# One transfer for x and the context, K's first weight piece in two halves, new load order and step counts

### What is the reference?

```python
x = x + tanh(g_xattn) * cross_attention(layernorm(x), ctx)   # per core: x 128 x 512, ctx 128 x 512
#   Q: 32 heads of 128, K and V: 8 heads of 128, causal mask, softmax, then Wd (512 x 4096)
n = layernorm(x)
g = n @ dequant_nf4(gate_q, gate_absmax).T                   # 1792 x 512, 4-bit codes held as int32
u = n @ dequant_nf4(up_q, up_absmax).T
x = x + tanh(g_ffn) * (silu(g) * u) @ dequant_nf4(down_q, down_absmax).T
```

### What does the change do?

x (with the two gates) and the transposed context become one array, brought by one transfer of 513 KB into one tile, and every reader waits on one semaphore. K's first piece comes as two halves of 512 KB with rows of 4 KB, as all others do. `LOADS` and both tables of step counts are new.

```diff
@@ -104,11 +104,9 @@
         DVE_STEPS.insert(DVE_STEPS.index((CHUNK_PART.index(part), "scale")), (part, "spread"))
 
 
-ACT_COUNTS = (0, 4, 0, 0, 0, 4, 0, 0, 2, 0, 2, 1, 0, 3, 3, 1, 3, 0, 1, 2, 2, 0, 3, 3,
-    1, 3, 0, 3, 3, 0, 0, 3, 2, 0, 1, 2, 2, 4, 0, 3, 0, 5, 4, 2, 4, 1, 2, 3,
-    2)
-DVE_COUNTS = (0, 0, 0, 2, 1, 1, 3, 2, 2, 5, 4, 4, 2, 6, 2, 8, 2, 3, 2, 1, 0, 0, 0, 4,
-    2, 0, 6, 6, 6, 4, 8)
+ACT_COUNTS = (2, 0, 2, 0, 0, 4, 0, 0, 1, 2, 1, 1, 0, 2, 5, 3, 0, 0, 3, 0, 2, 0, 3, 3, 2, 0, 0, 3, 3, 1, 0, 4, 1,
+    0, 1, 2, 2, 4, 0, 3, 0, 5, 7, 0, 4, 2, 5, 0)
+DVE_COUNTS = (0, 0, 1, 1, 1, 1, 5, 0, 2, 5, 4, 4, 4, 3, 6, 3, 6, 1, 1, 0, 0, 0, 2, 4, 1, 5, 1, 8, 6, 3)
 
 
 def shares(counts, steps):
@@ -122,10 +120,10 @@
 
 
 
-LOADS = "xtpcppppppscpppccppppcpcpppsppcppcppcppppcppcpppcpcpppcpppcccccscc"
-
-
-def build(nc, x, ctx_t, weights, ff_q, gate_scales, up_scales, down_scales, out):
+LOADS = "xpcpppppspcpppcppcppcpppcpppscpppcppcppppcpcpppcppcppcpppcscccccc"
+
+
+def build(nc, x_ctx, weights, ff_q, gate_scales, up_scales, down_scales, out):
     with ExitStack() as stack:
         def sb(name, shape, dt=F32, on=None):
             return (on or stack).enter_context(nc.sbuf_tensor(name, shape, dt))
@@ -145,7 +143,10 @@
         held, bent = ([sb(f"{n}{i}", [P, CHUNK]) for i in range(2)] for n in ("held", "bent"))
         warm = sb("warm", [P, 1])
 
-        xs = sb("xs", [P, D + 2])
+
+        tokens = sb("tokens", [P, D + 2 + KT * S])
+        xs = tokens[:, 0:D + 2]
+        ctx = tokens[:, D + 2:D + 2 + KT * S].rearrange("p (k s) -> p k s", k=KT)
         xn = sb("xn", [P, D])
         xn_t = sb("xn_t", [P, KT, P])
         ident = sb("ident", [P, P])
@@ -156,7 +157,6 @@
         eps_var, rstd, minus_half = sb("eps_var", [P, 1]), sb("rstd", [P, 1]), sb("minus_half", [P, 1])
         
 
-        ctx = sb("ctx", [P, KT, S])
         k_t = sb("k_t", [P, NG, S])
         v = sb("v", [P, NG, P])
         q_t = [sb(f"q_t{i}", [P, NE, S]) for i in range(2)]
@@ -175,8 +175,7 @@
         h_t = sb("h_t", [P, MT, P], F32, ffn)
         ffn.close()
 
-        x_in, ctx_in, out_done = sem("x_in"), sem("ctx_in"), [sem(f"out_done{half}") for half in range(2)]
-        block_in = [sem(f"block_in{e}") for e in range(NE)]
+        tokens_in, out_done = sem("tokens_in"), [sem(f"out_done{half}") for half in range(2)]
         piece_in = [[sem(f"piece_in{i}_{half}") for half in range(2)] for i in range(RING)]
         q_in, absmax_in = [sem(f"q_in{c}") for c in range(CHUNKS)], [sem(f"absmax_in{i}") for i in range(len(SCALE_PARTS))]
         ident_zero, ident_done = sem("ident_zero"), sem("ident_done")
@@ -222,12 +221,6 @@
         @block.sync
         def _(sp):
             def load_half_piece(n, half):
-                if n == 0:
-
-                    for e in (2 * half, 2 * half + 1):
-                        cols = slice((e - 2 * half) * D, (e - 2 * half + 1) * D)
-                        sp.dma_start(piece[0][:, e, :], weights[0][half][:, cols]).then_inc(block_in[e], 16)
-                    return
                 if n >= RING and half == 0:
                     sp.wait_ge(piece_used, n - RING + 1)
                 sp.dma_start(flat(piece[n % RING][:, HALVES[half], :]), weights[n][half][:, 0:PIECE // 2]
@@ -251,16 +244,14 @@
 
             half_pieces, chunks, groups = iter(range(2 * len(PIECES))), iter(range(CHUNKS)), iter(range(len(SCALE_PARTS)))
             for what in LOADS:
-                if what == "t":
-                    sp.dma_start(flat(ctx[:, :, :]), ctx_t[:, 0:KT * S]).then_inc(ctx_in, 16)
-                elif what == "p":
+                if what == "p":
                     load_half_piece(*divmod(next(half_pieces), 2))
                 elif what == "c":
                     load_chunk(next(chunks))
                 elif what == "s":
                     load_absmax(next(groups))
                 else:
-                    sp.dma_start(xs[:, :], x[:, 0:D + 2]).then_inc(x_in, 16)
+                    sp.dma_start(tokens[:, :], x_ctx[:, 0:D + 2 + KT * S]).then_inc(tokens_in, 16)
             for half, cols in enumerate(LEFT_RIGHT):
                 sp.wait_ge(sum_done, 1 + half)
                 sp.dma_start(out[:, cols], xs[:, cols]).then_inc(out_done[half], 16)
@@ -378,7 +369,7 @@
             proj_copy(("k", 0))
             fill()
             proj_copy(("q", 0))
-            act.wait_ge(x_in, 16)
+            act.wait_ge(tokens_in, 16)
             nc.scalar.activation(gate[:, :], xs[:, D:D + 2], ACT.Tanh).then_inc(gate_done, 1)
             for s in range(SLOTS):
                 if s == 1:
@@ -488,7 +479,7 @@
                     dequantise(c, part)
 
             fill()
-            dve.wait_ge(x_in, 16)
+            dve.wait_ge(tokens_in, 16)
             nc.vector.bn_stats(stats[:, :], xs[:, 0:D]).then_inc(stats_done, 1)
             dve.wait_ge(stats_done, 1)
             nc.vector.bn_aggr(mv[:, :], stats[:, :]).then_inc(mv_done, 1)
@@ -556,7 +547,7 @@
 
             def piece_wait(n, half):
 
-                pe.wait_ge(piece_in[n % RING][half], 16 * (n // RING + (n % RING != 0)))
+                pe.wait_ge(piece_in[n % RING][half], 16 * (n // RING + 1))
 
             def project(what, between=None):
 
@@ -576,9 +567,7 @@
                     for e in range(NE):
                         if e == NE // 2 and between is not None:
                             scores(between)
-                        if i == 0:
-                            pe.wait_ge(block_in[e], 16)
-                        elif e % 2 == 0:
+                        if e % 2 == 0:
                             piece_wait(i, e // 2)
                         if (i, e) == (0, TURN_AT):
                             xn_turn(y_ps, slice(0, KT), 2)
@@ -659,7 +648,7 @@
             pe.wait_ge(ident_done, 1)
             keep_busy(y2_ps, WARM_UP)
 
-            pe.wait_ge(ctx_in, 16)
+            pe.wait_ge(tokens_in, 16)
             project(("k", 0))
             pe.wait_ge(xn_t_done, 1)
             project(("q", 0))
@@ -762,8 +751,8 @@
     shared = lay_out(**{n: np.asarray(w) for n, w in weights.items()})
     gates = np.broadcast_to(np.concatenate([np.asarray(g_xattn), np.asarray(g_ffn)]), (S, 2))
     shared = {n: np.ascontiguousarray(a) for n, a in shared.items()}
-    maps = [{"x": padded(np.concatenate([x[b][:, MODEL_ORDER], gates], axis=1)),
-             "ctx_t": padded(ctx[b].T.reshape(P, KT * S)), **shared} for b in range(CORES)]
+    maps = [{"x_ctx": padded(np.concatenate([x[b][:, MODEL_ORDER], gates, ctx[b].T.reshape(P, KT * S)], axis=1)), **shared}
+            for b in range(CORES)]
 
     nc = bacc.Bacc("TRN2", target_bir_lowering=False, num_devices=1)
     args = {n: nc.dram_tensor(n, a.shape, mybir.dt.from_np(a.dtype), kind="ExternalInput").ap() for n, a in maps[0].items()}
```

### What did one profiled run look like?

The page is one execution under the profiler, slowest core; times in us unless marked ns, Lnnn a source line. Parts: engine busy times, 40 slices in busy tenths (PEclk is TensorE's granted clock), DMA queues, the critical chain, the costliest instruction groups (busy, mean ns, idle before and its releaser), DMA issues.

```text
span 143.4 us, 2055 instructions; the slowest of 8 cores (141.7 to 143.4 us)
## 1 busy us (share of the span) xinstructions
PE 135.0 (94%) x674; PEld 92.8 (65%) x674; DVE 112.9 (79%) x191; ACT 114.5 (80%) x191; POOL 5.7 (4%) x13
## 2 busy tenths in 40 slices
PE   5767999999999999999999999999999999999990
PEld 5667997788759958855957846447644454774450
DVE  0413008897979999999969979899997999999952
ACT  4048118999999978999999999998499989999300
POOL 8400000000000000000000000000200000000000
PEclk9996999999999999999999999999999999999999
DMA  4999999999999999999999999999940000000002
GB/s 131 217 293 322 327 339 327 323 359 344 336 338 315 337 300 327 346 321 348 322 338 314 350 345 327 337 321 334 307 171 9 0 0 0 0 0 0 0 0 73
DMA packets 9833, 34.05 MB, mean 237 GB/s; under 512 B 1104, under 2 KB 1360, under 8 KB 9688
## 3 DMA queue, kind: packets, MB, share of 16 engines
q1 hardware_dynamic: 9824, 33.94, 72.9%
HBM read 33.67 MB, written 0.26 MB: 237 GB/s over the span
## 4 chain that ended last, share of the span: by engine, by line
PE 81%; ACT 7%; DMA 6%; SPq 1%; issue 1%; DVE 1%; DVEq 0%
PE bank L586 21%; PE bank L643 17%; PE bank L619 17%; PE bank L705 8%; DMA piece<-weights 6%; PE bank L596 5%; PE bank L611 4%; PE bank L632 2%; PE bank L573 2%; ACT prob L337 2%; PE bank L604 2%; ACT bent L313 2%; ACT line L313 1%; PE bank L651 1%; PE bank L657 1%
## 5 line engine op out<-in xcount | busy, mean ns | idle before, releaser
L429 DVE SCALAR_TENSOR_TENSOR line<-line,held 128x1024 f32<-128x1024 f32 x21 | 25.7, 1223 | 7.1 <-ACT held L313 6.7
L586 PE MATMUL bank<-xn_t,piece 128*128 128x128 f32 x256 | 29.9, 275 | 0.0
L586 PEld LDWEIGHTS bank<-xn_t,piece 128*128 128x128 f32 x256 | 29.3, 192 | 0.5 <-issue 0.5
L619 PE MATMUL bank<-piece,o_t 128*128 128x512 f32 x56 | 26.3, 592 | 0.0
L446 DVE SCALAR_TENSOR_TENSOR ff_w<-line,absmax 128x1024 f32<-128x1024 f32 x21 | 25.6, 1219 | 0.2
L433 DVE SCALAR_TENSOR_TENSOR line<-line,bent 128x1024 f32<-128x1024 f32 x21 | 25.6, 1218 | 0.0
L643 PE MATMUL bank<-ff_w,xn_t 128*128 128x512 f32 (+1 forms) x64 | 24.6, 540 | 0.0
L313 ACT ACTIVATE held<-held 128x1024 f32<-128x1024 f32 x21 | 22.2, 1059 | 1.0 <-DVE held L425 1.0
L313 ACT ACTIVATE bent<-ff_w 128x1024 f32<-128x1024 int32 x21 | 22.2, 1059 | 0.6 <-DMA ff_w<-ff_q 0.6
L313 ACT ACTIVATE line<-ff_w 128x1024 f32<-128x1024 int32 x21 | 22.2, 1059 | 0.0
L313 ACT ACTIVATE bent<-bent 128x1024 f32<-128x1024 f32 x21 | 22.2, 1058 | 0.0
(11 more groups left out here) (58 smaller groups left out, 116.2 us busy)
## 6 DMA issues: line engine op xcount, KB each, us to landing
piece<-weights SPq DMA_DIRECT2D x38, 512.0 KB, 12.1
ff_w<-ff_q SPq DMA_DIRECT2D x21, 512.0 KB, 13.3
piece<-weights SPq DMA_DIRECT2D x4, 256.0 KB, 7.0
absmax<-down_scales SPq DMA_DIRECT2D x1, 1024.0 KB, 21.2
xs<-x SPq DMA_DIRECT2D x1, 257.0 KB, 3.3
ctx<-ctx_t SPq DMA_DIRECT2D x1, 256.0 KB, 3.8
out<-xs SPq DMA_DIRECT2D x1, 192.0 KB, 1.9
absmax<-up_scales SPq DMA_DIRECT2D x2, 40.0 KB
```

The costliest lines, as they stand in the source:

```text
L429: nc.vector.scalar_tensor_tensor(total, total, CEILING, held[c % 2][:, :], ALU.min, ALU.add).then_inc(summed, 1)
L586: mm = nc.tensor.matmul(bank[:, e * P:(e + 1) * P], w[:, e, k * P:(k + 1) * P], tokens[:, k, :], start=(k == 0), stop=(k == KT - 1))
L619: mm = nc.tensor.matmul(y_ps[:, :], o_t[g % 2][:, e, :], piece[i % RING][:, e, :], start=(g == 0 and e == 0), stop=(g == NG - 2 and e == N ...
```

### How long did it take before?

| | |
|---|---|
| time, median of 3 runs | 145.21 us (144.84 to 145.24) |
| profiled execution, span of the slowest core (core 4) | 143.4 us |
| spans of the eight cores | 141.7 to 143.4 us |
| core 0, core 4: span, mean granted TensorE clock | 141.7 us, 1.000; 143.4 us, 0.988 |
| TensorE, ScalarE, VectorE busy on core 4 | 135.0, 114.5, 112.9 us |
| DMA | 34.05 MB, 237 GB/s over the span |
| 256 KB blocks of K: issue to landing | 7.0 us, median of 4 |

### What was predicted before the run?

TensorE was taken to bound the kernel, through Q's start. Wider rows (1.4 us) plus clock (0.5 us) gave 1.9 us off; about a tenth coming back left 1.8 us, so 143.4 us, range 142.1 to 145.3.

### What happened to the run time?

About level: a run takes 0.4% more time than it did.

The changed kernel takes 145.86 us (median of 22 runs) against 145.19 us for the kernel before (22 runs, taken beside them): ratio 1.004, 95% interval 1.002 to 1.006. It is slower by about 0.6 us. Executions in which one die ran at a clearly lower granted clock than the other are left out of every ratio.

What follows compares the result with a forecast made beforehand.

Steps and rivals of the forecast that it cites:

- TensorE sets the end, so the span is Q's start plus a fixed stretch: Whole span: TensorE waits only 0.3 us from Q's first to last matmul, so only the first 15 us can shorten it.
- a tenth of a microsecond: End of the span: last chunk ready at 137.7 us, barely ahead of its matmuls; about this much of the gain lost.
- The strongest way to slower: New counts put two conversion steps of 1.06 us ahead of a copy TensorE needs; near 145.9 us; slower overall 0.17.
- Rows of 4 KB bring 327 GB/s where narrow rows bring 228, 1.4 us: Early loads: the 1 MB left after 4 us takes 3.2 us instead of 4.6 us, 1.4 us less.
- The clock loss may go, 0.5 us: K's last two blocks on core 4: half clock costs 1.6 us; a third of it, 0.5 us, counted as gained.

### Why was the prediction wrong?

The forecast was 143.4 us (142.1 to 145.3), 1.8 us faster; measured were 145.86 us against 145.19 us, 0.4% slower (interval of the ratio 1.002 to 1.006). The main cause of the outcome is the new load order with its step tables: put alone into the kernel before, they made it slower, ratio 1.005 (1.002 to 1.008), 0.67 us on the mean span of a core. Taken back out of the changed kernel, with filler matmuls in both, they freed 0.63 us again. The new transfers alone gave a ratio of 0.997 (0.994 to 1.000), 0.50 us less on the mean span, with the interval just reaching no change. The two multiply to 1.002, the lower end of the interval of the whole. They were measured on other chips than the result, and what fills the rest is not shown.

**"TensorE sets the end, so the span is Q's start plus a fixed stretch": this step failed.** TensorE was busy nearly all the way in the kernel before, but VectorE finished the last chunk of weights only half a microsecond before it was needed, and more idle time on VectorE than that becomes a wait of TensorE. The forecast saw that the chunk was barely ahead and charged a tenth of a microsecond. With the new tables VectorE waits 5.6 to 5.7 us instead of mostly 4.3 us for ScalarE's parts of the conversion, the last chunk comes 0.7 us later after Q's start on the mean, and TensorE waits 0.5 us for it on all eight cores. A wait of 0.3 us for the copy of q_t (the projected Q), on every core before, is gone, so the stretch from Q's start to the end grew by only 0.2 us in these two traces (128.5 to 128.7 us). On chips on which the loads landed later it was 0.7 to 1.1 us longer with the new order and tables than without (130.0 against 129.0 us, 129.8 against 129.1 us). There VectorE also waited up to 1.8 us for the second group of scales, which the new order issues 3.7 us later, on six of eight cores. The strongest way to slower that the forecast named, conversion steps ahead of a copy that TensorE needs, is near to this: the copy of p_t (the transposed softmax weights) was late by 0.6 to 0.8 us on three cores with the tables alone. But it is not where the loss is common to all cores, and that its 145.9 us is almost the measured time is luck: only part of that cost was there, and most of the gain was missing as well.

**"Rows of 4 KB bring 327 GB/s where narrow rows bring 228, 1.4 us": this term was far too large.** From 4 to 8 us the mean over eight cores rose from 224 to 246 GB/s, and from 197 to 224 GB/s between two kernels with the new tables and old transfers, and with the old tables and new transfers, on one chip; from 8 to 12 us it was 306 and 307 GB/s. The rate is low early with wide rows too. Summed to 12 us the core got 0.13 MB more (8.4 + 22.1 + 1.2 GB/s, each over 4 us), which at 307 GB/s is 0.4 us; that agrees with the 0.5 us that the transfers alone took off the span, and with Q's mean start of 13.39 us instead of 13.92 us. The same step is not seen in every execution: in the trace of the new transfers alone, on another chip, Q started at 14.64 us on the mean, of which 0.4 us went to a lost clock. The forecast took two stretches that differ in many things and laid the difference to the row width. The Trainium skill, page "DMA: Bandwidth & Descriptors", section "Specifications", puts the smallest transfer for line rate at 512 B; by that, rows of 2 KB were not slow to begin with, and the trace agrees better with it than with the forecast.

**"The clock loss may go, 0.5 us": the direction was wrong.** With the new transfers more cores, not fewer, lost clock at the start: 44% against 20% on one chip. It costs where the forecast put it: core 4 in the trace of before had Q's weights at 13.5 us and started Q at 15.11 us, after K's last blocks at half the clock. With the new transfers alone, the cores that lost clock ended after 143.73 us on the mean and the others after 142.94 us; before, 143.97 and 143.73 us. So the gain reached mainly the cores that kept their clock, and the time is that of the slowest core, which had lost clock in seven of eight executions. In the changed kernel, on the chip of the result, it was so in 18 of 21 executions without a lasting loss (low cores 143.44 us, the others 142.17 us), and the slowest core lay 1.4 us above the mean of the eight, against 1.0 us for the kernel before on another chip. That may be a part of the 0.6 us; it is not shown, for with the new transfers alone it was 1.0 us too. Nor does a run tell the lost clock from late data, as the cores that lose clock also get their data later: in the trace of the new transfers alone K's second half landed at 12.5 us on the four low cores and at 12.0 us on the others. Twelve more filler matmuls kept the clock on 44 of 44 cores and gained nothing, 143.71 us against 143.66 us, but they held up K themselves. The Trainium skill, page "TensorE: Matmul & The Clock Gate", section "Part 1: The HAM clock gate", says that the throttled state is the default and activity releases it. The runs with fillers agree, with no loss on 44 of 44 cores.

**Range.** One trace of the kernel before stood behind the sum, and its slowest core was one that had lost clock in that execution. Which core is the slowest changes from one execution to the next. The range, 142.1 to 145.3 us, ended 0.1 us above the time before, though the forecast gave slower a chance of 0.17.

Open: the load order and the two tables were not tried apart from each other, so how the 0.67 us divides between steps placed later and scales issued later is not shown. Nor is what a clock loss costs without late data and without fillers, and neither part was run alone on the chip of the result. Nor was a kernel with the new transfers and tables fitted to them.

### What carries over to other kernels?

An engine that is busy all the way does not alone set the end if a second one delivers its last input in the last microsecond: look at how far ahead the last delivery is, for all that delays it beyond that slack delays the end. Hand-set interleaving tables are a change of their own; time them apart from the edit that they come with, for here they ate more than the edit gave. And ask of a clock loss what TensorE does next: where it then waits for data the loss is free (0.26 us of wait were left after it), where the next data are there it costs its whole length (1.6 us). Where the slowest of eight cores is the measure, look at the spread of the cores beside their mean: here the transfers took 0.8 us off the cores that kept their clock and 0.2 us off the others.

### What did the runs show of the hardware?

- In the first 4 us a core moved 136 to 145 GB/s, from 4 to 8 us 197 to 246, from 8 to 12 us 298 to 307 (means of eight cores, four kernels), with rows of 2 KB and of 4 KB alike.
- After TensorE had idled for 1.9 to 2.3 us before K, the first matmuls of K ran at or partly at half the clock on some cores: 8 in 1.29 to 2.05 us instead of 1.13 us. On another core they took 1.13 us after 1.97 us of idling. Before K's second half, idling of 2.75 us was followed by 16 matmuls in 3.68 us, and of 2.44 us, on another core, by 16 in the full speed's 2.05 us.
- The chip matters more than the change: the kernel before took 145.2, 146.6 and 160.8 us on three chips or sets of them, the last with a granted clock near 0.89 from about 16 us on. On a fourth it took 147.0 us once, and 152.5 to 169.0 us in ten executions in which some cores had a mean clock near 0.94 or 0.83.
- Such a loss for a whole execution can fall on two of a die's four cores: on the fourth chip cores 4 and 5 ran at 0.94 for 151 us and cores 6 and 7 at 1.00 for 143 us.
